# Attention by g in one operand of high and low parts, with the product by Ww behind it

**Profile.** The page is one execution under the profiler, slowest core; times in us unless marked ns, Lnnn a source line. Parts: engine busy times, 40 slices in busy tenths (PEclk is TensorE's granted clock), DMA queues, the critical chain, the costliest instruction groups (busy, mean ns, idle before and its releaser), DMA issues.

```text
span 345.0 us, 4916 instructions; the slowest of 8 cores (339.3 to 345.0 us)
## 1 busy us (share of the span) xinstructions
PE 260.4 (75%) x1521; PEld 212.6 (62%) x1521; DVE 271.9 (79%) x580; ACT 188.6 (55%) x473; POOL 182.0 (53%) x183
## 2 busy tenths in 40 slices
PE   2969999999999999999999998951212741318465
PEld 1557988999898998889998875341111321104344
DVE  0679999899998999999998567779995665746864
ACT  1458799877898768868887552020222242222353
POOL 4353257432475322334343023787878787778770
PEclk9999999999999999999999999975555785556988
DMA  7384010000100001000000054656555556555561
GB/s 191 120 245 157 2 36 0 0 3 2 36 0 2 0 3 35 2 0 2 1 3 0 2 198 149 179 152 191 159 167 166 174 156 200 164 172 167 167 211 55
DMA packets 10193, 31.64 MB, mean 92 GB/s; under 512 B 1735, under 2 KB 2680, under 8 KB 10168
## 3 DMA queue, kind: packets, MB, share of 16 engines
q0 software_dynamic: 6480, 21.24, 21.0%
q1 hardware_dynamic: 3688, 10.10, 9.7%
HBM read 27.02 MB, written 3.13 MB: 87 GB/s over the span
## 4 chain that ended last, share of the span: by engine, by line
PE 45%; POOL 25%; DVE 10%; issue 10%; ACT 5%; DMA 4%; POOLq 0%; SPq 0%; DVEq 0%; ACTq 0%
POOL patch L1243 25%; PE ps L532 15%; PE ps L473 9%; PE ps L465 9%; DVE e_lo L980 2%; PE ps L402 2%; DMA x_own<-in_x 2%; PE ps L415 2%; PE ps L590 2%; DVE nmax L962 2%; PE ps L417 1%; PE ps L416 1%; ACT e_sb L760 1%; PE ps L445 1%; DMA patch<-patch_table,idx 1%
## 5 line engine op out<-in xcount | busy, mean ns | idle before, releaser
L1243 POOL DMA_INDIRECT patch<-patch_table,idx x81 | 100.2, 1237 | 33.6 <-issue 24.4
L1198 POOL TENSOR_SCALAR a_sb<-e_sb,rden 128x640 f32<-128x640 f32 x72 | 57.7, 802 | 93.4 <-DVE rden L970 93.3
L772 ACT ACTIVATE e_hi<-ps 128x256 fp32r<-128x256 f32 (+1 forms) x144 | 60.3, 437 | 24.9 <-PE ps L473 21.4
L980 DVE TENSOR_TENSOR e_lo<-ps,e_hi 128x256 fp32r<-128x256 f32 (+1 forms) x144 | 65.7, 481 | 6.4 <-ACT e_hi L772 4.5
L640 PE MATMUL ps<-w,samp 128*128 128x128 f32 x81 | 21.7, 393 | 61.5 <-DVE samp L1165 60.4
L473 PE MATMUL ps<-w,a_sb 128*128 128x128 f32 x360 | 67.3, 273 | 0.5 <-DVE e_lo L980 0.4
L1152 DVE TENSOR_TENSOR patch<-patch,wts 128x512 f32<-128x512 f32 (+2 forms) x29 | 39.2, 1352 | 26.4 <-DMA patch<-patch_table,idx 26.2
L640 PEld LDWEIGHTS ps<-w,samp 128*128 128x128 f32 x81 | 13.1, 193 | 71.0 <-DVE samp L1165 67.5
L760 ACT ACTIVATE e_sb<-ps,nmax 128x576 f32<-128x576 f32 x72 | 53.1, 738 | 5.7 <-DVE nmax L962 5.5
L843 ACT ACTIVATE patch<-patch,wts 128x128 f32<-128x128 f32 x64 | 20.4, 390 | 65.4 <-DMA patch<-patch_table,idx 65.4
L465 PE MATMUL ps<-phi,theta 128*128 128x288 f32 x288 | 52.9, 306 | 3.3 <-DMA phi<-phi 2.2
(11 more groups left out here) (101 smaller groups left out, 372.6 us busy)
## 6 DMA issues: line engine op xcount, KB each, us to landing
x_rest<-in_x SPq DMA_DIRECT2D x6, 576.0 KB, 8.5
patch<-patch_table,idx POOLq DMA_INDIRECT x81, 3.7
phi<-phi SPq DMA_DIRECT2D x4, 288.0 KB, 3.0
patch_table<-stage SPq DMA_DIRECT2D x3, 384.0 KB, 2.5
patch_table<-stage SPq DMA_DIRECT2D x2, 512.0 KB, 2.7
x_own<-in_x SPq DMA_DIRECT2D x1, 576.0 KB, 7.5
wd<-in_w_conv SPq DMA_DIRECT2D x1, 576.0 KB, 9.7
x_own<-in_x SPq DMA_DIRECT2D x1, 384.0 KB, 6.0
```

What stands on the lines that cost most here:

```text
L772: act.activation(e_hi[:, u % 2, k0:k1, span], ps[:, turned_bank(n, part), 0:(k1 - k0) * CH].rearrange("p (k n) -> p k n", n=CH), ACT.Copy) ...
L980: dve.tensor_tensor(e_lo[:, u % 2, k0:k1, span], ps[:, turned_bank(n, part), 0:(k1 - k0) * CH].rearrange("p (k n) -> p k n", n=CH), e_hi[: ...
L1198: pool.tensor_scalar(a_sb[:, n % 4, :].rearrange("p (h m) -> p h m", h=2), with_twin(e_sb[:, n % 4, :]), rden[:, n % 4:n % 4 + 1], 0.0, AL ...
L1243: pool.indirect_dma_start(patch[:, n % NCH, k].rearrange("p j o -> p (j o)"), None, patches, bass.IndirectOffsetOnAxis(ap=idx[:, n * KK + ...
```

**Starting point.**

| | before |
|---|---|
| median of 3 runs | 347.74 us (346.44 to 348.78) |
| the profiled execution | 346.83 us; span 345.0 us |
| spans of the 8 cores | 339.3 to 345.0 us |
| mean granted clock of TensorE | 0.871 to 0.885 |
| TensorE busy | 260.4 us (75%) |
| VectorE busy | 271.9 us (79%) |
| ScalarE busy | 188.6 us (55%) |
| GpSimd busy | 182.0 us (53%) |

**Task.**

```python
# a non-local block with batch normalization over the whole batch, then a deformable 3x3 convolution
g_x = maxpool2x2(conv1x1(x, Wg, bg)).reshape(B, Ci, -1)        # B 4, C 128, Ci 64, H W 48
phi_x = maxpool2x2(conv1x1(x, Wp, bp)).reshape(B, Ci, -1)      # 576 keys
theta_x = conv1x1(x, Wt, bt).reshape(B, Ci, -1)                # 2304 queries
a = softmax(einsum('bcn,bcm->bnm', theta_x, phi_x), axis=-1)
y = einsum('bnm,bcm->bcn', a, g_x).reshape(B, Ci, H, W)
x = batchnorm_train(conv1x1(y, Ww, bw), gamma, beta) + x
om = conv3x3(x, w_off, b_off)                                  # offsets and mask
cols = bilinear_gather(x, py, px) * sigmoid(om[:, 18:])[:, None]
out = relu(batchnorm(einsum('bckhw,ock->bohw', cols, w) + b))
```

**Patch.** The keys' operand of the attention is now g itself: it is turned by TensorE (`turn_g`), split, and its high and low parts lie side by side in one operand of 2 x 64 columns. A unit's sum then holds y by the high parts in 64 rows and by the low parts in the other 64. ScalarE copies the sum out of its bank (`copy_y`), and one fp32 product with Ww, which lies twice in its operand, adds both and multiplies (`mix`), into the same bank. Of the half block of keys the low part is written into the free half of `e_hi`, so `e_lo` has four blocks. In images 1 to 3 GpSimd adds the bias of phi and g and makes the low part of phi. The declarations of tiles and semaphores that follow from this are left out below.

```diff
...
 TPI = UPI * NCH
-SIDE_JOBS = [("phi_g", u) for u in range(UPI)] + [("theta", u) for u in range(UPI)] + [("out", 0), ("out", 1)]
+SIDE_JOBS = [("phi_g", u) for u in range(UPI)] + [("theta", u) for u in range(UPI)] + [("turn_g", 0)]
 KEY_PARTS = ((0, 2), (2, FULL + 1))
 BN0_STEPS = 8
...
             phi = sb("phi", [C, B, 2, M], F32R, scope=att)
             theta = sb("theta", [C, UNITS, UN], F32R, scope=att)
-            gw_hi = sb("gw_hi", [CH, B, MK, C], F32R, scope=att)
-            gw_lo = sb("gw_lo", [CH, B, MK - 1, C], F32R, scope=att)
+            g_parts = sb("g_parts", [CH, B, MK, 2, CI], F32R, scope=att)
+            y_sb = sb("y_sb", [C, UN], scope=att)
             e_sb = sb("e_sb", [CH, 4, M], scope=att)
             e_hi = sb("e_hi", [CH, 2, MK, UN], F32R, scope=att)
-            e_lo = sb("e_lo", [CH, 2, MK, UN], F32R, scope=att)
+            e_lo = sb("e_lo", [CH, 2, FULL, UN], F32R, scope=att)
             a_sb = sb("a_sb", [CH, 4, M2], scope=att)
             nmax = sb("nmax", [CH, 4], scope=att)
             den = sb("den", [CH, 4], scope=att)
...
             banks = ET_BANK if n < TILES - TPI else ET_BANK + (SIDE_BANK,)
             return banks[(len(KEY_PARTS) * n + part) % len(banks)]
-        def attended(u):
-            return ps[:, Y_BANK if u < UNITS - 1 else F_BANK[TILES % 2], 0:UN]
+        def attended(u, c0):
+            return ps[:, Y_BANK if u < UNITS - 1 else F_BANK[(TILES + (c0 > 0)) % 2], 0:UN]
+        def mixed(u):
+            return ps[:, Y_BANK if u < UNITS - 1 else F_BANK[TILES % 2] + 1, 0:UN]
+        def y_parts(u):
+            return ((0, NCH),) if u < UNITS - 1 else ((0, NCH - 1), (NCH - 1, NCH))
+        def turned_g():
+            return side(MK * CI).rearrange("p (k o) -> p k o", o=CI)
         def side_job(n):
...
                 if u % UPI:
                     pe.wait_ge(pooled, u)
                 else:
-                    pe.wait_ge(gw_ready, len(KEY_PARTS) * (u // UPI))
+                    pe.wait_ge(g_ready, u // UPI)
                 pe.wait_ge(w_low, 2)
                 pe.wait_ge(x_low, u - UPI + 1)
                 project_parts(u, 0).then_inc(pg_done, 1)
...
                     pe.wait_ge(pooled, u + UPI)
                 project_parts(u, 1).then_inc(theta_done, 1)
-            def project_out(b, i):
-                if i == 0:
-                    pe.wait_ge(pg_ready, b + 1)
-                    if b:
-                        pe.wait_ge(theta_ready, UPI * (b + 1))
-                else:
-                    pe.wait_ge(gw_ready, len(KEY_PARTS) * b + i)
-                k0, k1 = KEY_PARTS[i]
-                for k in range(k0, k1):
-                    at = side((k1 - k0) * C)[:, (k - k0) * C:(k - k0 + 1) * C]
-                    if k < FULL:
-                        mm = pe.matmul(at, pg[CI:C, b, FULL_AT[k]:FULL_AT[k] + CH], ww[CI:C, :], start=True, stop=True)
-                    else:
-                        for p0 in (0, HALF):
-                            mm = pe.matmul(at[p0:p0 + HALF], pg[CI:C, b, HALF_AT:HALF_AT + HALF], ww[CI:C, :],
-                                           start=True, stop=True)
-                mm.then_inc(gw_done, 1)
+            def turn_g(b):
+                pe.wait_ge(pg_ready, b + 1)
+                if b:
+                    pe.wait_ge(theta_ready, UPI * (b + 1))
+                for k in range(FULL):
+                    pe.transpose(turned_g()[:, k, :], pg[CI:C, b, FULL_AT[k]:FULL_AT[k] + CH], ident[CI:C, CI:C])
+                for p0 in (0, HALF):
+                    mm = pe.matmul(turned_g()[p0:p0 + HALF, FULL, :], pg[CI:C, b, HALF_AT:HALF_AT + HALF],
+                                   ident[CI:C, CI:C], start=True, stop=True)
+                mm.then_inc(g_turned, 1)
             def project_beside(n):
...
                     tr.then_inc(et_done, 1)
-            TERMS = [(k, w, e_hi) for k in range(FULL) for w in (gw_hi, gw_lo)] + [(FULL, gw_hi, e_hi)] \
-                + [(k, gw_hi, e_lo) for k in range(MK)]
-            LOWS = FULL * 2 + 1
+            TERMS = [(k, e_hi) for k in range(FULL)] + [(k, e_lo) for k in range(FULL)] + [(FULL, e_hi)]
+            TERM_SPLIT = ((0, 5), (5, len(TERMS)), (len(TERMS), len(TERMS)))
+            LOWS = FULL
             def weigh(u, lo, hi, c0=0, c1=NCH):
...
                     for part in range(2):
                         pe.wait_ge(high_done[part], NCH * u + c1)
                     if u % UPI == 0:
-                        pe.wait_ge(gw_ready, len(KEY_PARTS) * (u // UPI + 1))
+                        pe.wait_ge(g_ready, u // UPI + 1)
                     if u == UNITS - 1:
-                        pe.wait_ge(exp_done, TILES - 1)
+                        pe.wait_ge(exp_done, TILES - (c0 == 0))
                     elif u:
                         pe.wait_ge(stat_done, u)
                 for i in range(lo, hi):
-                    k, w, e = TERMS[i]
+                    k, e = TERMS[i]
                     if i == LOWS:
                         for part in range(2):
                             pe.wait_ge(low_done[part], NCH * u + c1)
-                    mm = pe.matmul(attended(u)[:, c0 * CH:c1 * CH], w[:, u // UPI, k, :],
+                    mm = pe.matmul(attended(u, c0)[:, c0 * CH:c1 * CH], g_parts[:, u // UPI, k].rearrange("p h o -> p (h o)"),
                                    e[:, u % 2, k, c0 * CH:c1 * CH], start=(i == 0), stop=(i == len(TERMS) - 1))
-                if lo < hi == len(TERMS) and c1 == NCH:
+                if lo < hi == len(TERMS):
                     mm.then_inc(y_done, 1)
+            def mix(u):
+                for i, (c0, c1) in enumerate(y_parts(u)):
+                    pe.wait_ge(y_copied, u + 1 + i)
+                    pe.matmul(mixed(u)[:, c0 * CH:c1 * CH], ww, y_sb[:, c0 * CH:c1 * CH], start=True, stop=True)\
+                        .then_inc(wy_done, 1)
             for u in range(UPI):
                 project_phi_g(u)
             for u in range(UPI):
                 project_theta(u)
-            project_out(0, 0)
+            turn_g(0)
             pe.wait_ge(theta_ready, UPI)
             pe.wait_ge(phi_ready[0], 16)
             scores(0)
             scores(1)
-            project_out(0, 1)
             scores(2)
-            third = -(-len(TERMS) // NCH)
             for n in range(TILES):
                 if n + 3 < TILES:
                     scores(n + 3)
                 u, c = (n - 1) // NCH - 1, (n - 1) % NCH
-                t0, t1 = (c * third, min(len(TERMS), (c + 1) * third)) if u >= 0 else (0, 0)
-                first = min(t1, t0 + (FIRST_TERMS if c < NCH - 1 else third))
+                t0, t1 = TERM_SPLIT[c] if u >= 0 else (0, 0)
+                first = min(t1, t0 + FIRST_TERMS)
                 weigh(u, t0, first)
                 for k in range(MK):
                     turn_key_block(n, k)
                     weigh(u, min(t1, first + k), min(t1, first + k + 1))
+                if u >= 0 and c == NCH - 1:
+                    mix(u)
                 project_beside(n)
-            weigh(UNITS - 2, (NCH - 1) * third, len(TERMS))
-            weigh(UNITS - 1, 0, len(TERMS), 0, NCH - 1)
-            weigh(UNITS - 1, 0, len(TERMS), NCH - 1)
+            mix(UNITS - 2)
+            for part in y_parts(UNITS - 1):
+                weigh(UNITS - 1, 0, len(TERMS), *part)
+            mix(UNITS - 1)
             def stay_warm(count):
...
             act.wait_ge(w0_loaded, 16)
             preload(ACT.Exp, 0)
-            def gw_high_part(b, i):
-                k0, k1 = KEY_PARTS[i]
-                act.wait_ge(gw_done, len(KEY_PARTS) * b + i + 1)
-                act.activation(gw_hi[:, b, k0:k1, :], side((k1 - k0) * C).rearrange("p (k o) -> p k o", o=C), ACT.Copy)\
-                    .then_inc(gw_high, 1)
+            def g_high_part(b):
+                act.wait_ge(g_turned, b + 1)
+                act.activation(g_parts[:, b, :, 0, :], turned_g(), ACT.Copy).then_inc(g_high, 1)
             def phi_high(b):
...
                                    ps[:, turned_bank(n, part), 0:(k1 - k0) * CH].rearrange("p (k n) -> p k n", n=CH),
                                    ACT.Copy).then_inc(high_done[part], 1)
+            def copy_y(u):
+                for i, (c0, c1) in enumerate(y_parts(u)):
+                    act.wait_ge(y_done, u + 1 + i)
+                    if u and i == 0:
+                        act.wait_ge(wy_done, u)
+                    act.activation(y_sb[:, c0 * CH:c1 * CH], attended(u, c0)[:, c0 * CH:c1 * CH], ACT.Copy).then_inc(y_copied, 1)
             def copy_wy(u):
-                act.wait_ge(y_done, u + 1)
+                act.wait_ge(wy_done, u + 1)
                 r0 = 1 + ROWS * u
-                wy = attended(u)
+                wy = mixed(u)
                 if u == UPI - 1:
                     act.activation(xp[:, 1:1 + W], wy[:, UN - W:UN], ACT.Identity, bias=par[:, P_BW:P_BW + 1])
```

(85 more changed lines are left out.)

**Effect.** Slower: a run takes 8.5% more time than it did.

| | before | after |
|---|---|---|
| median (4 runs each) | 347.69 us | 377.5 us |
| ratio of after to before | | 1.085 (95%: 1.081 to 1.089) |
| span of core 6 in the profiled execution | 345.0 us | 373.0 us |
| end of the attention on core 6 (the last statistics end) | 195.05 us | 220.99 us |
| TensorE busy on core 6 up to that end | 183.7 us | 190.1 us |

The kernel is 8.5% slower. One of the four runs of after, the profiled one (384.46 us), was a slow one in which core 3 alone ran longer (382.7 us, the others 368.3 to 373.4), so the ratio and all times of kernels from here on leave such runs out (the median of after is then 376.3 us), and profiles are read on core 6, which is also the core that the page of before shows. Of the 28.0 us by which its span grew, 25.9 lie ahead of the end of the attention.

The account below looks back on a forecast made before the run. The prediction took TensorE and VectorE to bind together from 30 to 200 us. VectorE +3, waits +3, end +2, start -1, less some 3 us for shorter other waits, summed to +4 us: 352 us, range 343 to 360.

Parts of the forecast that it names:

- slower by over 1%: Whole kernel: the likeliest of three outcomes at 0.50, against 0.26 for within 1% and 0.24 for faster by over 1%.
- TensorE is relieved, 10 us: Attention units on TensorE: fewer products save 0.3 us a unit, 7 us over 24, and dropping g's multiplication some 3 us.
- VectorE gets 2 to 5 us more, 0.1 to 0.16 us a tile: VectorE in 72 tiles: splitting the subtraction adds 7 to 11 us; work moved to GpSimd and fewer splits save about 5.5.
- VectorE waits 0.5 to 0.9 us in 18 units, and its present idle time absorbs 10 us of that: Statistics ahead of the row maximum: VectorE waits for the new product, 9 to 16 us, about 10 absorbed by existing idle time.
- A less busy TensorE shortens other waits, -3 us: Waits elsewhere in the kernel: TensorE's lower load was to shorten them by some 3 us.
- The last unit ends 2 us later: End of the attention: the last unit has a copy and a product more, costing 2 us.
- The prologue gains 1 us: Prologue, ahead of the attention: claimed to become 1 us shorter.
- Faster if TensorE alone sets the pace: 340 us: Whole kernel, rival case: TensorE's 10 us saved, less 2 us at the end, give 340 us; faster by over 1%: 0.24.

**Why the prediction was wrong.**

The prediction said 352 us (343 to 360) and slower by over 1% as the likeliest; it is slower, by 29.8 us (377.5 for 347.7) and not by 4. **The main cause is the detour of each unit's sum: TensorE, ScalarE's copy, TensorE's product, VectorE's statistics, one after the other, 24 times, in the one bank of the sum, at a place where VectorE has nothing else that it may do.** VectorE's idle time ahead of the statistics rose from 3.1 to 26.4 us, and the attention ended 25.9 us later. Each of the following times is set against the kernel before on the same occasion, the changed kernel lying 28.6 us over it by the median that is used beside them (376.3 us). With the copy and the product moved ahead in their engines' orders the kernel took 363.6 us, 15.1 over; with the half block's low part made again in one subtraction with the rest, which gives it to both halves of its operand and a product more, 362.3, 13.8 over; with the copy left out as well, the product reading other data of the same size, 346.9, as before the change. A smaller cause is VectorE's own work on the half block of keys: put alone into the kernel before, it cost 8.5 us.

Below, a unit of the last image, where no work for a next image runs beside, is called bare, and so is a tile of it; a bare unit is timed from the start of one statistics to the next. It took 5.70 us before and 7.36 after.

Point by point:

- *TensorE is relieved, 10 us.* It was, but it didn't count. In 70 to 110 us TensorE was busy for 36.0 us of 40, for 39.6 before. The new product was under-priced: 19 of them took 16.4 us, 0.86 each and not 0.67. Up to the end of the attention TensorE's busy time even rose, from 183.7 to 190.1 us, with fewer records (1090 for 1181). Without the copy and with one subtraction the bare unit is 5.64 us, for 5.70 before, where 0.3 less was reckoned. In that kernel the six units of the second and of the third image took 42.64 and 39.22 us, for 44.31 and 40.99 before, so there 0.28 and 0.30 us a unit were gained; those of the first took 46.14 for 44.33. How much of this is TensorE's is not shown, since work had also moved from VectorE to GpSimd.
- *VectorE gets 2 to 5 us more, 0.1 to 0.16 us a tile.* **This term was mis-sized.** Up to the end of the attention VectorE's busy time rose by 7.4 us (167.4 to 174.8), and where the tiles follow each other closely time is lost that durations don't show: a bare tile of VectorE took 1.51 us before and 1.95 us after, 0.44 more. VectorE's timeline before:

```profile
176.08 0.74 DVE L962 TENSOR_REDUCE nmax<-ps 128x1 f32<-128x576 f32 x1
176.74 0.15 DVE L970 RECIPROCAL rden<-den 128x1 f32<-128x1 f32 x1
176.81 0.87 DVE L980 TENSOR_TENSOR e_lo<-ps,e_hi 128x256 fp32r<-128x256 f32 x2
177.59 0.75 DVE L962 TENSOR_REDUCE nmax<-ps 128x1 f32<-128x576 f32 x1
```

  and after:

```profile
184.97 0.76 DVE L975 TENSOR_REDUCE nmax<-ps 128x1 f32<-128x576 f32 x1
185.76 0.16 DVE L983 RECIPROCAL rden<-den 128x1 f32<-128x1 f32 x1
185.84 0.74 DVE L995 TENSOR_TENSOR e_lo<-ps,e_hi 128x256 fp32r<-128x256 f32 x2
186.59 0.29 DVE L1000 TENSOR_TENSOR e_hi<-ps,e_hi 64x128 fp32r<-64x128 f32 x1
186.92 0.76 DVE L975 TENSOR_REDUCE nmax<-ps 128x1 f32<-128x576 f32 x1
```

  Before, each instruction starts 0.08 to 0.09 us ahead of the end of the one in front. After, the half block's instruction, the row maximum behind it and the reciprocal behind that each start 0.01 to 0.04 us behind the end. Start to start the row maximum went from 0.66 to 0.79 us and the subtractions from 0.78 to 1.08. Durations alone hide this. The Trainium skill, page "VectorE: DVE Perf Modes", section "Two Vector instructions with no wait between them", models an instruction as held until all in front have finished when an input starts in another quadrant of 32 partitions than the first input that the last instruction reading that memory took from it, or its output in another than the last one written there. By that rule just these three are held here, since the half block's instruction starts at partition 64 and the others at 0 (the reciprocal is the first behind it to read SBUF, as the row maximum reads PSUM), and the trace agrees: these three and no other of the tile start behind the end of the one in front. The price is not 0.44 us in every tile. Where theta's low part, which starts at partition 64 too, came between the subtractions and the row maximum, the time from the row maximum to that low part was 1.63 to 1.77 us before and 1.82 to 1.84 after (three tiles of the last but one image each). Added alone to the kernel before, the split half block cost 8.5 us (7.1 and 9.9 in its two runs); with one subtraction put back alone in the changed kernel, 6.9 us came back.
- *VectorE waits 0.5 to 0.9 us in 18 units, and its present idle time absorbs 10 us of that.* **This is the step that failed.** That VectorE would arrive first and wait was right. The size of one wait was nearly right too, 1.10 us in bare units, but in part by luck: the copy of a bare unit's sum started 2.14 us after the sum was ready (210.53 for 208.39 us), behind exponentials that themselves waited for VectorE; the prediction counted the turns and the copy, not this place in ScalarE's order. All 24 units wait and not 18: the first six wait for ScalarE's copy into the image, 5.6 us, which now stands behind the next tile's high parts. Far less was absorbed than reckoned: the waits ahead of the statistics grew by 23.3 us and all of VectorE's idle time up to the end of the attention by 18.5 (27.7 to 46.2), so 4.8 us went into former idle time and not 10. With the 7.4 us more of busy time these 18.5 make up the 25.9. In 70 to 110 us VectorE's busy time fell to 33.6 us of 40, for 37.5, while the kernel got slower: its next row maximum could not be taken before the statistics.
- *A less busy TensorE shortens other waits, -3 us.* No such gain is seen beyond those 4.8 us, and TensorE itself waited more: the attention held 11.4 us in which TensorE wasn't busy before (195.05 less 183.65), and 30.9 after (220.99 less 190.06).
- *The last unit ends 2 us later.* It didn't: the time from its neighbour's statistics to its own is 2.88 us in both, and the step before that took 5.53 us for 4.83. So this term was 0.7 us.
- *The prologue gains 1 us.* It didn't on this core: the first statistics started at 40.97 us, for 40.27.
- *Faster if TensorE alone sets the pace: 340 us.* It did not once the change was in. With the detour cut by leaving the copy out the kernel took 346.9 us.

What isn't settled: of the 28.0 us by which the span of that core grew, 2.1 lie behind the attention (152.0 us for 149.95); the same stretch took 145.9 to 152.7 us in the profiles of the other kernels, so they are within what it varies by. The costs don't add: moving the copy and the product gave 13.5 us, the one subtraction 6.9, both 14.8, since each uncovers another chain of nearly the same length (a bare unit of 6.29 us by VectorE's work, 6.35 by the trip). The copy's own time on ScalarE (0.49 us a unit, 12 us in all) and its latency were taken away together and are not told apart.

**What to carry to other kernels.**

A step added between the producer and the consumer of a result costs by its trip as well as by its busy time, when the consumer is first in line on an engine that others wait for; add up the trip from the consumer's last free moment to its release, and look whether anything may run there. An idle share of a few per cent beside a full engine pays for little of new waits: here for 4.8 of 23.3 us. On VectorE price a new instruction by start-to-start times in the timeline, not by its duration, and keep instructions at the same start partition next to each other.

**What the runs showed of the hardware.**

A VectorE instruction on partitions 64 to 127 between others that start at 0 cost the overlap of 0.08 to 0.09 us three times, each start falling 0.01 to 0.04 us behind the end in front instead: at itself, at the one behind it and at the reciprocal after that. Two that both start at partition 64 did overlap (after, the half block's subtraction and theta's low part, which starts 0.07 us ahead of its end):

```profile
143.96 0.29 DVE L1000 TENSOR_TENSOR e_hi<-ps,e_hi 64x128 fp32r<-64x128 f32 x1
144.18 0.62 DVE L938 SCALAR_TENSOR_TENSOR theta<-ps,w,theta 64x384 fp32r<-64x384 f32 x1
```

Moved from VectorE to GpSimd, phi's low part went from 750 to 1412 ns, and the bias from 519 to 1727 ns, though GpSimd scales a wider tile (128x640) by a column of factors in 804 ns. TensorE waited for GpSimd's division twice, 1.0 us in all, in the kernel with one subtraction and no copy, and not before. With this work on GpSimd that kernel still ran as before the change, so no cost of it is seen in the whole.
